# Cross-attention with experts: where transposes and maxima stand among the projection's products, and which queue loads the second tokens

**Profiler page.** How to read it: one execution, slowest core, us unless ns; L and a number is a source line. 1 busy time by engine, 2 the same in 40 slices (tenths; PEclk the granted TensorE clock), 3 DMA queues, 4 the chain that set the end, 5 groups by cost and what they waited for, 6 DMA issues and landing times.

```text
span 833.9 us, 19913 instructions
## 1 busy us (share of the span) xinstructions
PE 816.0 (98%) x6682; PEld 464.8 (56%) x6682; DVE 650.0 (78%) x861; ACT 556.0 (67%) x1031; POOL 111.0 (13%) x271
## 2 busy tenths in 40 slices
PE   8899999999999999999999999999999999999997
PEld 7788777544444444444444444444444458788886
DVE  3346577599999999999999999999999988533434
ACT  4555433388888888888888888888888963211111
POOL 2810100203000200200200200110020312000000
PEclk9999999999999999999999999999999999999999
DMA  8898575152232233223223322322230030000101
GB/s 300 268 327 230 160 199 168 60 138 50 67 87 60 47 90 75 47 64 83 65 61 66 85 61 48 95 57 60 74 77 24 22 128 14 1 0 1 51 0 51
DMA packets 56276, 74.22 MB, mean 89 GB/s; under 512 B 14109, under 2 KB 38173, under 8 KB 56241
## 3 DMA queue, kind: packets, MB, share of 16 engines
q1 hardware_dynamic: 48720, 59.06, 27.4%
q10 hardware_dynamic: 7521, 14.69, 5.5%
HBM read 56.02 MB, written 17.70 MB: 88 GB/s over the span
## 4 chain that ended last, share of the span: by engine, by line
PE 90%; DMA 3%; ACT 2%; issue 2%; POOL 1%; DVE 1%; POOLq 0%; SPq 0%; ACTq 0%
PE psum L1073 28%; PE psum L102 26%; PE psum L1034 17%; PE psum L1054 14%; PE psum L383 2%; DMA wraw<-in_L_xattn_Wq_dram 2%; PE psum L396 1%; POOL vg L843 1%; PE psum L1107 1%; ACT probs L1161 1%; DMA tok<-in_ctx_dram 1%; ACT probs L1126 0%; PE psum L485 0%; PE psum L479 0%; PE psum L1574 0%
## 5 line engine op out<-in xcount | busy, mean ns | idle before, releaser
L1192 DVE TENSOR_REDUCE piece_max<-psum 128x2 f32<-128x804 f32 x512 | 488.5, 989 | 32.9 <-PE psum L1034 31.1
L1126 ACT ACTIVATE probs<-psum 128x512 f32<-128x512 f32 x790 | 429.2, 597 | 62.3 <-PE psum L1054 35.1
L1073 PE MATMUL psum<-probs,vg 128*32 128x256 f32 (+1 forms) x3328 | 264.4, 391 | 5.8 <-POOL vg L843 4.1
L1034 PE MATMUL psum<-ks,qs 48*128 48x402 f32 x1024 | 208.5, 399 | 0.9 <-DVE piece_max L1192 0.9
L1054 PE MATMUL psum<-qs,ks 50*128 50x512 f32 x790 | 177.3, 434 | 0.5 <-ACT probs L1126 0.5
L1034 PEld LDWEIGHTS psum<-ks,qs 48*128 48x128 f32 x1024 | 96.3, 183 | 109.7 <-issue 65.4
L1073 PEld LDWEIGHTS psum<-probs,vg 128*32 128x32 f32 (+1 forms) x3328 | 66.5, 107 | 124.2 <-ACT probs L1126 96.6
L1054 PEld LDWEIGHTS psum<-qs,ks 50*128 50x128 f32 x790 | 84.0, 180 | 65.6 <-ACT probs L1126 65.0
L616 DVE TENSOR_TENSOR tokTlo<-psum,tokThi 128x512 fp32r<-128x512 f32 (+1 forms) x60 | 39.7, 671 | 47.0 <-ACT tokThi L519 46.9
L519 ACT ACTIVATE tokThi<-psum 128x512 fp32r<-128x512 f32 (+1 forms) x60 | 34.5, 587 | 43.8 <-PE psum L383 43.8
L843 POOL COPY vg<-v 128x192 f32 (+1 forms) x64 | 15.2, 268 | 307.5 <-PE psum L1073 307.2
(11 more groups left out here) (157 smaller groups left out, 734.3 us busy)
## 6 DMA issues: line engine op xcount, KB each, us to landing
ks<-k_parts SPq DMA_DIRECT2D x64, 200.1 KB, 3.8
tok<-in_ctx_dram ACTq DMA_DIRECT2D x11, 1024.0 KB, 6.7
ks<-k_parts SPq DMA_DIRECT2D x64, 100.1 KB, 3.5
qs<-q_parts SPq DMA_DIRECT2D x64, 64.0 KB, 3.1
raw_pv<-pv SPq DMA_DIRECT2D x32, 128.0 KB, 2.6
k_parts<-outhi SPq DMA_DIRECT2D x12, 256.0 KB, 3.5
k_parts<-outlo SPq DMA_DIRECT2D x12, 256.0 KB, 4.0
x_tok<-in_x_dram ACTq DMA_DIRECT2D x8, 256.0 KB, 6.8
```

The lines of the kernel that those rows point to most:

```text
L1034: mm = pe.matmul(bank[:, half, 0:PIECE], qs[i % FOUR][rows, P * j:P * (j + 1)], ks[i % FOUR][rows, STARTS[piece]:STARTS[piece] + PIECE], s ...
L1073: mm = pe.matmul(pv_bank[32 * j:32 * (j + 1), :], vg[i % 2][0:keys(t), t, :], probs[s % FOUR][0:keys(t), S * j:S * (j + 1)], start=t == 0, ...
L1126: nc.scalar.activation(probs[s % FOUR][0:keys(t), HALF * half:HALF * (half + 1)], score_bank[n % HALVES % 3][0:keys(t), :], ACT.Exp, scale ...
L1192: nc.vector.tensor_reduce(both[:, :, step:step + 1], bank[:, :, 0:PIECE], AX.X, ALU.max).then_inc(rows_free, 1)
```

**Old kernel.**

| | us |
|---|---|
| median of 3 runs | 840.39 (839.42 to 844.0) |
| profiled execution, its own time | 835.39 |
| its span | 833.9 |
| TensorE busy | 816.0 (98%) |
| VectorE busy | 650.0 (78%) |
| ScalarE busy | 556.0 (67%) |
| GpSimd busy | 111.0 (13%) |

**Computes.**

```python
def reference(x, ctx, Wq, Wk, Wv, Wo, gate_w, u, g, d):   # x 4x256x512, ctx 4x1601x512, float32
    # cross-attention: 32 heads of 16, 8 key/value heads
    q, k, v = layernorm(x) @ Wq, ctx @ Wk, ctx @ Wv
    scores = einsum('bhqd,bhkd->bhqk', q, k) * 16 ** -0.5
    x = x + (softmax(scores) @ v) @ Wo
    # 16 experts of 56, top 2
    n = layernorm(x)
    probs = softmax(n @ gate_w.T)                 # the two largest, made to add up to 1, are w
    h = silu(n @ g.T) * (n @ u.T)
    return x + einsum('bei,hei,be->bh', h, d, w)
```

**Change tried.** Token tiles are transposed as pairs, at hooks 0 and 3 instead of one at each of hooks 0, 1, 3 and 5. Expert tiles go as pairs at hooks 2 and 6, beginning with hook 6 of job 1. Row maxima stand at hooks 1, 3, 5 and 7 (1, 3, 4 and 5 in the last job) instead of 0, 2, 4 and 5, and come ahead of the transposes of the same hook on TensorE and VectorE. The second tokens (1 MB) are issued by SyncE behind the key weights, where SyncE waited for their landing, and the first x rows by SyncE behind the query weights; both were ScalarE's.

```diff
-    TILE_HOOK = {0: 0, 1: 1, 3: 2, 5: 3}
+    TILE_HOOK = {0: (0, 1), 3: (2, 3)}
     W_TILES = 3 * FC + 1
-    W_PLACES = [(n, hook) for n in (1, 2, 3, 4, 6, 7) for hook in (2, 4, 6, 7)]
-    W_HOOKS = {place: at for at, place in enumerate(W_PLACES[:W_TILES])}
+    W_PLACES = [(1, 6)] + [(n, hook) for n in (2, 3, 4, 6, 7) for hook in (2, 6)]
+    W_HOOKS = {place: (2 * at, 2 * at + 1) for at, place in enumerate(W_PLACES)}
     ROW_PLACES = [(QUERIES[1], m) for m in range(C)] + [(n, hook) for n in range(QUERIES[1] + 1, N_JOBS)
-                                                        for hook in (0, 2, 4, 5)]
+                                                        for hook in ((1, 3, 5, 7) if n < N_JOBS - 1 else (1, 3, 4, 5))]
...
+    def load_x(queue, u):
+
+        for j in range(4):
+            queue.dma_start(x_tok[j][:], x_rows[P * (4 * u + j):P * (4 * u + j + 1), :]).then_inc(x_tok_loaded[j], 16)
...
         load_weights(0, k.wv, D + P)
         load_weights(1, k.wk, D)
-        sp.wait_ge(tok_loaded[1], 16)
+        load(nc.sync, 1)
         load_raw(0)
         load_raw(1)
         load_weights(2, k.wq)
         load_weights(3, k.wq)
+        load_x(nc.sync, 0)
         for n in range(2, RING):
             load_raw(n)
...
         def beside(n, hook):
 
-            if hook in TILE_HOOK:
-                turn(n + 1, TILE_HOOK[hook])
-            if (n, hook) in W_HOOKS:
-                turn_weights(W_HOOKS[n, hook])
             rows_beside(n, hook)
+            for j in TILE_HOOK.get(hook, ()):
+                turn(n + 1, j)
+            for at in W_HOOKS.get((n, hook), ()):
+                turn_weights(at)
...
             if j == 3 and n not in QUERIES:
-                load(v_no(n) + 2)
-            if j == 3 and n in (0, QUERIES[0]):
-                load_x(0 if n == 0 else 1)
+                load(nc.scalar, v_no(n) + 2)
+            if j == 3 and n == QUERIES[0]:
+                load_x(nc.scalar, 1)
...
         turn(0, 0)
-        act.wait_ge(first_loaded[1], 16)
-        load(1)
         for j in range(1, 4):
             turn(0, j)
```

More of the change, by code:

```diff
@@ L218, in project @@
     WARM = 8
-    TILE_HOOK = {0: 0, 1: 1, 3: 2, 5: 3}
+    TILE_HOOK = {0: (0, 1), 3: (2, 3)}
     W_TILES = 3 * FC + 1
-    W_PLACES = [(n, hook) for n in (1, 2, 3, 4, 6, 7) for hook in (2, 4, 6, 7)]
-    W_HOOKS = {place: at for at, place in enumerate(W_PLACES[:W_TILES])}
+    W_PLACES = [(1, 6)] + [(n, hook) for n in (2, 3, 4, 6, 7) for hook in (2, 6)]
+    W_HOOKS = {place: (2 * at, 2 * at + 1) for at, place in enumerate(W_PLACES)}
     ROW_PLACES = [(QUERIES[1], m) for m in range(C)] + [(n, hook) for n in range(QUERIES[1] + 1, N_JOBS)
-                                                        for hook in (0, 2, 4, 5)]
+                                                        for hook in ((1, 3, 5, 7) if n < N_JOBS - 1 else (1, 3, 4, 5))]
     SCORE_PLACE = (N_JOBS - 1, 6)
     ROW_HOOKS = {place: step for step, place in enumerate(ROW_PLACES)}
-    assert len(ROW_HOOKS) == EARLY and len(W_HOOKS) == W_TILES
+    assert len(ROW_HOOKS) == EARLY and 2 * len(W_HOOKS) == W_TILES
     NORM_PLACES = (((2, 2), (2, 4), (2, 6), (3, 1), (3, 3), (3, 5)), ((6, 0), (6, 2), (6, 4), (6, 5), (6, 6), (6, 7)))
@@ L258, in tokens, with load @@
         return x_tok[j][:, part] if n in QUERIES else tok[v_no(n) % 2][0:rows(n), j, part]
+    def load(queue, v):
+        if v >= len(V_JOBS):
+            return
+        kind, b, r = JOBS[V_JOBS[v]]
+        if kind == "tails":
+            src = k.ctx[:, SK - LAST:SK, :].rearrange("b p d -> p b d")
+        else:
+            src = k.ctx[b, 4 * P * r:4 * P * (r + 1), :].rearrange("(t p) d -> p t d", p=P)
+        queue.dma_start(tok[v % 2][0:rows(V_JOBS[v]), :, :], src).then_inc(tok_loaded[v % 2], 16)
+    def load_x(queue, u):
+        for j in range(4):
+            queue.dma_start(x_tok[j][:], x_rows[P * (4 * u + j):P * (4 * u + j + 1), :]).then_inc(x_tok_loaded[j], 16)
     def load_first(queue, j):
@@ L492, in scalar @@
         act.sem_inc(v_free, 1)
[L494 to L509, removed]
         def turn(n, j):
@@ L539, in beside @@
         def beside(n, hook):
[L541 to L544, removed]
+            for j in TILE_HOOK.get(hook, ()):
+                turn(n + 1, j)
+            for at in W_HOOKS.get((n, hook), ()):
+                copy_weights(at)
             u, part = NORM_HOOKS.get((n, hook), (None, None))
@@ L618, in beside @@
         def beside(n, hook):
-            if hook in TILE_HOOK:
-                turn(n + 1, TILE_HOOK[hook])
-            if W_HOOKS.get((n, hook)) == 3 * FC:
+            if (n, hook) in ROW_HOOKS:
+                k.early_step_dve(dve, ROW_HOOKS[n, hook])
+            for j in TILE_HOOK.get(hook, ()):
+                turn(n + 1, j)
+            if 3 * FC in W_HOOKS.get((n, hook), ()):
                 dve.wait_ge(w_copied, W_TILES)
@@ L626, in beside @@
                                         ).then_inc(gate_lo, 1)
-            if (n, hook) in ROW_HOOKS:
-                k.early_step_dve(dve, ROW_HOOKS[n, hook])
             if (n, hook) in NORM_HOOKS:
```

**Estimate beforehand.** TensorE was taken to bound the projection, the first 160 us, so only gaps and switches could be saved. Terms 3.1 + 0.6 + 0.3 + 0.9 - 0.2 = 4.7 us gave 835.7 us, range 832.5 to 839.0.

**After the run.** Faster: a run takes 0.74% less time than it did.

The changed kernel took 833.31 us in the median against 839.42 for the kernel before, 15 runs of each. The ratio is 0.9926, with a 95% interval of 0.9896 to 0.9955: faster by 0.7%. The profiled execution took 833.31 us, its span is 831.6.

A forecast was written before the change was run, and what follows sets the result against it.

The forecast's parts named there:

- the likeliest case: Whole kernel: faster by over 0.5%, chance 0.60; within 0.5% had 0.36, slower 0.04.
- the sum: Projection, first 160 us: 3.1 + 0.6 + 0.3 + 0.9 - 0.2 = 4.7 us saved, all on the path.
- Step 1: Early projection: TensorE's waits of 0.81 and 1.84 us for expert tiles go, about 3.1 us by starts.
- both reasons: Early expert-tile gaps: loads follow the second tokens without a wait, and expert tiles are turned later; together about 3.1 us.
- Step 2: Job 1: the 0.54 us wait for a low part goes as the last pair is turned earlier, about 0.6 us.
- Step 3: Transposes in the projection: pairing itself gives next to nothing, 0.3 us allowed in all.
- The strongest case for slower: Early projection: late loads on one queue stall TensorE some 3 us net, giving 843.5 us; slower had chance 0.04.
- Step 4: Row maxima: even spreading removes the 0.51 us wait and a few small ones, 0.9 us, less some 0.2 us.
- the second term: Row maxima: those now following a product instead of a transpose take back some 0.2 us.

**Why the prediction was right.**

The measured 833.31 us lies inside the range of 832.5 to 839.0, 2.4 us below the predicted 835.7, and faster by over 0.5% was the likeliest case. About 1.0 of the 2.4 is the starting point: the forecast counted from 840.39 us for the kernel before, which measured 839.42 beside the changed one. The first score matmul, which marks the end of the projection, started at 155.41 and 155.76 us in two executions of the changed kernel and at 161.50 before. That is 5.7 to 6.1 us earlier, where the sum said 4.7. Without the start of the very first product, which the sum did not have and which varies by itself, it is 4.9 to 5.1 us.

**The main cause is the order of the loads.** Before, SyncE held the expert tiles and query weights back until the second tokens had landed (first of them issued at 11.21 us), and the fifth expert tile until GpSimd had split the query weights into high and low parts, at 29.7 us. The chain that ended last in the kernel before goes that way (start, time, what):

```profile
6.27 4.92 DMA tok<-in_ctx_dram
...
12.57 13.52 DMA wraw<-in_L_xattn_Wq_dram
...
26.14 1.05 POOL whi L339
...
27.26 2.41 POOL wlo L341
...
29.68 2.74 DMA raw<-in_L_ffn_g_dram
```

In the changed kernel SyncE issues the second tokens, two expert tiles and the query weights without a wait:

```profile
2.75 0.51 SPq L269 DMA_DIRECT2D tok<-in_ctx_dram  x1
3.30 0.99 SPq L297 DMA_DIRECT2D raw<-in_L_ffn_g_dram  x2
4.34 1.52 SPq L283 DMA_DIRECT2D wraw<-in_L_xattn_Wq_dram  x2
```

TensorE stood for 0.81 and 1.84 us at expert tiles before. With the new loads alone, every transpose and maximum at its old place, these waits were gone and the projection ended 3.26 us earlier (158.24 us), 2.57 of it between the first product and the first maximum. The timed ratio of that kernel, 0.9971 (0.9940 to 1.0002), is not clear of 1, so the trace carries this. With the new places alone, the old loads kept, the kernel was not faster (ratio 1.0023, 0.9982 to 1.0065). In its trace the split ended at 31.78 us, TensorE waited 3.41 and 1.12 us for one expert pair, and the projection ended 3.10 us later than before, about 1.9 of that by a lower clock and some by loads that landed later than in the kernel before. So later places for the expert tiles do not stand in for earlier loads. The rest of the gain is the places and pairs on top of the new loads: 1.2 to 1.4 us up to the first maximum and 1.08 behind it.

**Step 1, the early gaps, 3.1 us: right in mechanism.** The prediction named both reasons, no wait on the queue and later expert tiles, and did not part them. The first suffices. How much of it is the missing wait and how much the place of x was parted only with the new places: with x left on ScalarE the stretch from the first product to the first maximum was 2.54 us shorter than before, new places included, and with x behind the query weights another 1.2 to 1.5 us shorter. The Trainium skill says of this, on the page "DMA: Bandwidth & Descriptors" in "Issuing engines are not separate DMA queues", that transfers issued by different engines share the same 16 DMA engines and interleave. The traces agree: with x on ScalarE the split of the query weights ended at 27.9 us, with x behind them at 24.1.

**Step 2, the wait of job 1 for its last low part, 0.6 us: right, with something given back.** The wait of 0.54 us is gone; with the new loads alone, the last tile at its old place, it was 0.20. In its place TensorE waits 0.69 us (0.42 in the second execution) for the third tokens. It wants them at 15.81 us instead of 16.64, and they took 9.5 us from issue to landing, with the loads moved forward in flight, where no token load of the first 30 us took over 7.0 before. The sum did not have this. The strongest case for slower had named late loads as the risk; it came true at about a fifth of its 3 us.

**Step 3, pairing itself, 0.3 us: right.** With all tiles alone again and the rest kept, the projection ended 0.9 to 1.3 us later, but about 0.5 us of that lies ahead of the first product; by stretches pairs are worth 0.64 us, and two waits for low parts, 0.56 and about 0.3, account for all of it. A pair cost 0.87 us before the change already, twice the 0.44 of a lone tile.

**Step 4, evened maxima, 0.9 less 0.2 us: the sign of the second term was wrong.** The stretch from the first maximum to the end of the projection is 71.11 us before and 70.03 after, so 1.08 us and not 0.7. The 0.51 us wait went as said. The other wait for a reduction, 0.37 us in the last job, stayed (0.38), so the 0.9 was too much and it was luck that the sum came near. For putting the maximum ahead of the transposes does not cost, it saves: product to product takes 1.81 us with the maximum first and 1.93 with the transposes first, and a job from 9 on takes 9.92 to 9.97 us instead of 10.07. What the prediction did not see at all is that pairs make the new places of the maxima necessary. With pairs and the old places the stretch was 72.01 us: 1.29 us of low parts stand ahead of a reduction on VectorE, and ten maxima started late by some 1.6 us in all. The gain of the places is 1.98 us against that, and 0.90 of it only undoes what pairs would cost.

**What is open.** The first product of job 0 started 0.87 to 1.02 us earlier in the two changed executions, but 0.11 to 0.68 earlier in the four other kernels that issue the second tokens on SyncE, and 0.42 earlier in the one that does not. A part of the 6.09 us may therefore be the chance of first loads. It is a small part: most of the early start was used up at the third tokens, whose transposes began at 16.50 and 16.42 us, beside 16.64 before. The clock is the other unknown: in one execution of the changed kernel it was at 0.50 from 160 to 165 us, after TensorE had been busy nearly throughout, which took back about 4 us, and in another it was not. All sizes by stretches are from one profile of each kernel, two of the changed one.

**What to carry to other kernels.**

A queue that waits for one landing holds back everything behind it, and the price can show two jobs later at a transfer that only waits for a split of what came late: look at the issue times of the whole queue, not at the transfer that TensorE waits for. Moving the consumer to a later place does not replace an earlier issue; here it brought nothing measurable alone and 1.2 to 1.4 us on top of the earlier loads. Two small pieces of work side by side bring little by themselves, but they move bursts onto the engine that drains them, and whatever shares that engine has to be placed between the bursts.

**What was not expected of the hardware.**

The order of short matmuls of different kinds has a price. A product, a pair of 48-row maxima matmuls and four transposes take 1.81 us to the next product in this order and 1.93 with the maxima last, 0.12 us for the order alone. It is not a wait for a bank: four transposes to the maxima behind them take 0.53 us also at the very first maximum (89.86 to 90.39 us in the kernel before), when the banks are free. Behind the transposes of the values the order matters less, 1.32 us with the maxima first and 1.36 with them last.

Issuing can stall without a wait in the program. In the changed kernel the four x loads on SyncE took 7.23 us to issue, and the expert loads behind them followed only at 13.17:

```profile
5.90 7.23 SPq L274 DMA_DIRECT2D x_tok<-in_x_dram  x4
...
13.17 12.25 SPq L297 DMA_DIRECT2D raw<-in_L_ffn_g_dram  x5
```

On ScalarE, behind less, the same four took 1.97 us in the kernel before. TensorE waited for none of the loads behind them here. A store behind them would have been issued late as well, which no run shows.
